# Stacked fp32r scores, a slot pipeline over all heads, and a fused maximum in three attention stages

**Profiler page.** One profiled execution on the slowest core, in us unless ns is written; L12 is line 12 of the kernel. 1 busy time (PEld: TensorE's weight loads), 2 busy tenths in 40 slices (PEclk: granted clock), 3 DMA queues, 4 the chain that ended last, 5 costly groups with the idle time before them and its releaser, 6 DMA issues. The chain is left out here.

```text
span 2923.5 us, 40558 instructions
## 1 busy us (share of the span) xinstructions
PE 2296.0 (79%) x11552; PEld 1807.6 (62%) x11552; DVE 1591.0 (54%) x4140; ACT 1322.2 (45%) x4166; POOL 927.1 (32%) x1053
## 2 busy tenths in 40 slices
PE   3599989997469999999998973468991229999787
PEld 2477776665247777777787762456880217777666
DVE  3677762224346666776684235553334577766324
ACT  1355553331157666666674121464770105555321
POOL 0355550005233333333340000540007006555325
PEclk9999999997689999999999985788995559999788
DMA  5400012323300000000000100611543000000354
GB/s 211 164 25 25 25 38 89 93 89 116 123 0 1 1 1 1 1 1 1 1 1 28 48 25 2 252 54 45 161 147 103 16 15 23 5 1 1 122 164 140
DMA packets 95446, 172.41 MB, mean 59 GB/s; under 512 B 17875, under 2 KB 73135, under 8 KB 93625
## 3 DMA queue, kind: packets, MB, share of 16 engines
q1 hardware_dynamic: 76856, 126.47, 12.7%
q0 software_dynamic: 18432, 44.05, 4.8%
HBM read 111.76 MB, written 65.01 MB: 60 GB/s over the span
## 5 line engine op out<-in xcount | busy, mean ns | idle before, releaser
L1222 POOL TENSOR_TENSOR a_s<-a_s,a_rinv 128x128 f32<-128x128 f32 (+1 forms) x512 | 243.3, 505 | 263.5 <-DVE a_rinv L1398 259.5
L1349 ACT ACTIVATE a_s<-a_s,a_nmax 128x128 f32<-128x128 f32 (+1 forms) x512 | 227.7, 446 | 181.5 <-DVE a_nmax L1392 177.2
L851 POOL DMA_INDIRECT f_yg<-y,l_slot x128 | 126.3, 987 | 383.8 <-issue 366.6
L1789 POOL TENSOR_TENSOR a_rcos<-a_qk,a_cos 128x1280 f32<-128x1280 f32 x32 | 93.2, 2911 | 403.8 <-ACT a_qk L1963 403.8
L211 POOL DMA_INDIRECT xg<-all_xn,l_slot_d x192 | 194.0, 1011 | 39.3 <-issue 39.3
L605 DVE TENSOR_TENSOR e_hid<-e_gate,e_pG 128x128 f32<-128x128 f32 (+1 forms) x192 | 59.3, 309 | 234.5 <-ACT e_gate L580 234.5
L1288 PE MATMUL a_pv<-a_pT,a_v 128*128 128x256 f32 x512 | 161.1, 397 | 17.8 <-ACT a_pT L1359 17.8
L2063 DVE SCALAR_TENSOR_TENSOR a_s<-a_pS,all_cmask 128x384 f32<-128x384 f32 x128 | 71.4, 558 | 172.9 <-PE a_pS L1870 172.9
L1268 PE MATMUL a_ring<-a_kT,a_qT 128*128 128x256 f32 x512 | 163.4, 403 | 0.0
L1392 DVE TENSOR_REDUCE a_nmax<-a_s 128x1 f32<-128x128 f32 (+1 forms) x512 | 156.7, 348 | 8.8
L1388 DVE SCALAR_TENSOR_TENSOR a_s<-a_ring,all_cmask 128x384 f32<-128x384 f32 x256 | 139.9, 547 | 25.0 <-PE a_ring L1268 22.5
(11 more groups left out here) (289 smaller groups left out, 6481.5 us busy)
## 6 DMA issues: line engine op xcount, KB each, us to landing
e_xs<-xg SPq DMA_DIRECT2D x176, 128.0 KB, 2.2
y<-e_ys SPq DMA_DIRECT2D x176, 128.0 KB, 1.7
l_wres<-in_L_resident SPq DMA_DIRECT2D x3, 4224.0 KB
xg<-blank_zeros SPq DMA_DIRECT2D x4, 3072.0 KB
s_w<-in_L_bank SPq DMA_DIRECT2D x32, 384.0 KB, 4.0
l0e_wres<-in_L_resident SPq DMA_DIRECT2D x4, 2432.0 KB
f_w<-in_L_bank SPq DMA_DIRECT2D x16, 448.0 KB, 3.2
f_w<-in_L_shared SPq DMA_DIRECT2D x14, 448.0 KB, 3.7
```

Source lines behind the costliest of these rows:

```text
L851: nc.gpsimd.indirect_dma_start(out=yg[i % GR][:, :], out_offset=None, in_=y, in_offset=bass.IndirectOffsetOnAxis(ap=slot[:, t, j:j + 1], a ...
L1222: last = nc.gpsimd.tensor_tensor(rows, rows, rinv[:, h, t:t + 1].broadcast_to([P, hi - lo]), ALU.mult)
L1349: last = nc.scalar.activation(s[:, h % SLOTS, lo:hi], s[:, h % SLOTS, lo:hi], ACT.Exp, bias=nmax[:, h % SLOTS, t:t + 1], accum_out=rsum[:, ...
```

**Starting point.**

| | us |
|---|---|
| median of 3 runs | 2926.12 (2922.68 to 2927.64) |
| the profiled execution | 2925.24 |
| its span, first to last instruction | 2923.5 |
| attention of layer 0 (`a0`) | 94.56 to 432.75: 338.19 |
| attention of layer 1 (`a1`) | 783.76 to 1570.08: 786.32 |
| attention of layer 3 (`a3`) | 2393.66 to 2734.87: 341.21 |

**Reference program.**

```
H = 16; d_head = D // H                      # D = 256, d_head = 16
Q = (X @ Wq.T + bq).reshape(B, S, H, d_head) * scale
K = (X @ Wk.T + bk).reshape(B, S, H, d_head) * scale     # scale * scale = 1/4
V = (X @ Wv.T + bv).reshape(B, S, H, d_head)
scores = jnp.where(causal, einsum('bqhd,bkhd->bhqk', Q, K), -inf)
out = einsum('bhqk,bkhd->bqhd', softmax(scores), V).reshape(B, S, D)
return out @ Wo.T + bo
```

**Patch.**

**Scores.** Queries and keys are projected for 512 tokens (two batches) at a time, in four pieces of 128 features (q, q, k, k; L1283 of the new code) straight from `xT` into one PSUM bank `pj`. ACT adds the bias and rounds the piece to fp32r (`hi`), DVE writes what is left (`lo`); SP stores both to a DRAM buffer `qk_rows` and loads them back as stacks of 48 rows for each head: (hi, lo, hi) of q against (hi, hi, lo) of k, at partitions 0 and 64. A head's scores are then one fp32r matmul with 48 rows per span instead of an fp32 one with 128. The masked copies of k, `heads` and `xb` are gone.

**Pipeline.** The loop over batches is gone; all 128 heads run in one unrolled row of slots. In slot s PE does the scores of head s+4, then a piece if one is due, the transposes of head s, value projections or an output if due, and the values of head s−1. For heads 32c to 32c+31 the pieces of the next 32 heads are due in slots 32c+8, +11, +14 and +17; the first four are done ahead of all. `pv` and `oT` are double, `ring` has two banks. Values are projected per half of the features, with the bias added in DVE's copy; the output bias is added to `x` once, on POOL.

**Maximum.** In all three attentions one tensor_tensor_reduce per query tile adds the mask to the scores in PSUM, multiplies by minus the scale and keeps the row minimum, which is the negated maximum; the exponential then has scale −1. In layer 1 `s_read` is gone and PE may refill the bank after `max_ready`.

The diff, cut:

```diff
...
-        heads = sp.sb("heads", [P, HC])
-        bkh = sp.sb("bkh", [P, HS])
-        xb = sp.sb("xb", [P, KD, SEQ])
-        qT = sp.sb("qT", [P, KD, SEQ])
-        kT = sp.sb("kT", [P, HS, SEQ])
...
+        hi = [sp.sb(f"hi{i}", [P, CHUNK], F32R) for i in range(2)]
+        lo = [sp.sb(f"lo{i}", [P, CHUNK], F32R) for i in range(2)]
+        stack = [[sp.sb(f"{n}s{i}", [P, HC // 2, SEQ], F32R) for i in range(2)] for n in "qk"]
...
+                def store(i):
+                    c, n, k = PIECES[i]
+                    for part, ready, tiles, out in ((0, hi_ready, hi, hi_out), (1, lo_ready, lo, lo_out)):
+                        sync.wait_ge(ready, i + 1)
+                        sync.dma_start(qk_rows[n, part, k * P:(k + 1) * P, c * CHUNK:(c + 1) * CHUNK],
+                                       tiles[i % 2][:, :].bitcast(F32)).then_inc(out[i % 2], 16)
+
+                def load(b, half):
+                    c = b // 2
+                    for i in range(2):
+                        sync.wait_ge(hi_out[i], 16 * 2 * (c + 1))
+                        sync.wait_ge(lo_out[i], 16 * 2 * (c + 1))
+                    after(sync, s_done, HS * b + HC * (half - 1))
+                    for n, parts in ((0, (0, 1, 0)), (1, (0, 0, 1))):
+                        for odd in range(2):
+                            for j, part in enumerate(parts):
+                                rows = qk_rows[n, part, half * P:(half + 1) * P, b * SEQ:(b + 1) * SEQ].rearrange(
+                                    "(a o d) t -> o d a t", o=2, d=DH)[odd]
+                                at = 64 * odd + DH * j
+                                sync.dma_start(stack[n][half][at:at + DH, :, :].bitcast(F32), rows).then_inc(stacked[half], 16)
+
+                for i in range(4):
+                    store(i)
+                for c in range(NC):
+                    load(2 * c, 0)
+                    load(2 * c, 1)
+                    if c == 0:
+                        for to, of, loaded in resident:
+                            sync.dma_start(to, of).then_inc(loaded, 16)
+                    load(2 * c + 1, 0)
+                    if c + 1 < NC:
+                        for i in range(4 * c + 4, 4 * c + 8):
+                            store(i)
+                    load(2 * c + 1, 1)
...
+                pool.wait_ge(w_in, 16 * 8)
+                nc.gpsimd.tensor_tensor(const["x"][:, :, :], const["x"][:, :, :],
+                                        bob[:, :].unsqueeze(1).broadcast_to([P, NT, D]), ALU.add).then_inc(bo_added, 1)
...
+                def piece(i):
+                    c, n, k_out = PIECES[i]
+                    after(pe, hi_ready, i)
+                    after(pe, lo_ready, i)
+                    after(pe, v_ready, sent["values"])
+                    sent["pieces"] = i + 1
+                    for k in range(KD):
+                        last = nc.tensor.matmul(pj[:, :], wts[("wq", "wk")[n]][:, k, k_out * P:(k_out + 1) * P],
+                                                xT[:, k, c * CHUNK:(c + 1) * CHUNK], start=(k == 0), stop=(k == KD - 1))
+                    last.then_inc(piece_done, 1)
...
-                def scores(b, h):
-
-                    if h >= 4:
-                        pe.wait_ge(s_read, b * HS + (h - 3))
-                    c = h // HC
-                    nc.tensor.matmul(ring[h % 4][:, 0:P], qT[:, c, 0:P], kT[:, h, 0:P], start=True, stop=True)
-                    nc.tensor.matmul(ring[h % 4][:, P:SC], qT[:, c, P:SEQ], kT[:, h, :],
-                                     start=True, stop=True).then_inc(s_done, 1)
...
+                def scores(H):
+                    b, h = divmod(H, HS)
+                    half, a, r = h // HC, h % HC // 2, 64 * (h % 2)
+                    if h % HC == 0:
+                        pe.wait_ge(stacked[half], 16 * 12 * (b + 1))
+                    after(pe, max_ready, H - 1)
+                    q, k = (stack[n][half][r:r + ST, a, :] for n in range(2))
+                    nc.tensor.matmul(ring[H % 2][:, 0:P], q[:, 0:P], k[:, 0:P], start=True, stop=True)
+                    nc.tensor.matmul(ring[H % 2][:, P:SC], q[:, P:SEQ], k[:, :], start=True, stop=True).then_inc(s_done, 1)
...
+                def round_piece(i):
+                    n, k = PIECES[i][1:]
+                    act.wait_ge(piece_done, i + 1)
+                    after(act, hi_out[i % 2], 16 * (i // 2))
+                    after(act, lo_ready, i - 1)
+                    nc.scalar.activation(hi[i % 2][:, :], pj[:, :], ACT.Identity,
+                                         bias=bias[n][:, k:k + 1]).then_inc(hi_ready, 1)
...
+                def rest_piece(i):
+                    n, k = PIECES[i][1:]
+                    dve.wait_ge(hi_ready, i + 1)
+                    after(dve, lo_out[i % 2], 16 * (i // 2))
+                    nc.vector.scalar_tensor_tensor(out=lo[i % 2][:, :], in0=pj[:, :], scalar=bias[n][:, k:k + 1],
+                                                   in1=hi[i % 2][:, :], op0=ALU.add, op1=ALU.subtract).then_inc(lo_ready, 1)
...
-                def maxima(b, h):
-
-                    dve.wait_ge(turned, b * HS + (h + 1))
-                    dve.wait_ge(s_done, b * HS + (h + 1))
-                    nc.vector.scalar_tensor_tensor(out=s[:, h % SLOTS, :], in0=ring[h % 4][:, 0:SC], scalar=scale,
-                                                   in1=cmask[:, :], op0=ALU.mult, op1=ALU.add).then_inc(s_read, 1)
-                    dve.wait_ge(s_read, b * HS + (h + 1))
-                    for t, (lo, hi) in enumerate(spans):
-                        last = nc.vector.tensor_reduce(nmax[:, h % SLOTS, t:t + 1], s[:, h % SLOTS, lo:hi], AX_X,
-                                                       ALU.max, negate=True)
...
+                def maxima(H):
+                    j = H % RING
+                    dve.wait_ge(s_done, H + 1)
+                    after(dve, turned, H + 1 - RING)
+                    for t, lo_, hi_ in spans:
+                        last = nc.vector.tensor_tensor_reduce(s[:, j, lo_:hi_], ring[H % 2][:, lo_:hi_],
+                                                              const["cmask"][:, lo_:hi_], op0=ALU.add, scale=-scale,
+                                                              scalar=3.0e38, op1=ALU.min, accum_out=nmax[:, j, t:t + 1])
                     last.then_inc(max_ready, 1)
...
                     n, j = H // GQ, H % GQ
                     dve.wait_ge(s_done, H + 1)
                     after(dve, pT_done, H - 3)
-                    nc.vector.scalar_tensor_tensor(out=s[j][:, :], in0=pS[:, 0:SC], scalar=scale,
-                                                   in1=const["cmask"][:, :], op0=ALU.mult, op1=ALU.add).then_inc(s_read, 1)
-                    dve.wait_ge(s_read, H + 1)
                     for t, (lo, hi) in enumerate(spans):
-                        last = nc.vector.tensor_reduce(nmax[j][:, t:t + 1], s[j][:, lo:hi], AX_X, ALU.max, negate=True)
+                        last = nc.vector.tensor_tensor_reduce(s[j][:, lo:hi], pS[:, lo:hi], const["cmask"][:, lo:hi],
+                                                              op0=ALU.add, scale=-scale, scalar=3.0e38, op1=ALU.min,
+                                                              accum_out=nmax[j][:, t:t + 1])
                     last.then_inc(max_ready, 1)
                     dve.wait_ge(g_done, H + 1)
...
```

More of the change, by code:

```diff
@@ L1186, in attention_small @@
+        scaled = sp.sem("scaled")
         turned = sp.sem("turned")
@@ L1189, in attention_small, with after, piece_at, batch_at @@
         pv_done = sp.sem("pv_done")
-        inv_ready = sp.sem("inv_ready")
         o_ready = sp.sem("o_ready")
-        scaled = sp.sem("scaled")
-        v_zeroed = sp.sem("v_zeroed")
         out_done = sp.sem("out_done")
         added = sp.sem("added")
-        ident, ones, cmask = const["ident"], const["ones"], const["cmask"]
-        spans = ((0, P), (P, SC))
-        def batches(eng, run):
-            with eng.Fori(0, NB - 1) as b:
-                run(b, True)
-            run(NB - 1, False)
+        ident = const["ident"]
+        spans = ((0, 0, P), (1, P, SC))
+        PIECES = [(c, n, k) for c in range(NC) for n in range(2) for k in range(KD)]
+        def after(eng, sem, value):
+            if value > 0:
+                eng.wait_ge(sem, value)
+        def piece_at(slot):
+            c, left = divmod(slot + LEAD, 2 * HS)
+            return 4 * c + left // 3 if left % 3 == 0 and left < 12 and 0 <= c < NC else None
+        def batch_at(slot, ahead):
+            b, left = divmod(slot + ahead, HS)
+            return b if left == 0 and 0 <= b < NB else None
+        SLOTS_ALL = range(-LEAD, NH + 4)
         with nc.Block() as block:
@@ L1303, in run, with output @@
-                def run(b, more):
-                    for h in range(HS):
-                        if h + AHEAD < HS:
-                            scores(b, h + AHEAD)
-                        turn(b, h)
```

(52 more changed lines are left out.)

278 lines of the change are left out of this document (112 added, 166 removed).

**After the run.** The edit saved 1.7% of the run time.

The changed kernel takes 2873.41 us (median of 4 runs, 2868.05 to 2879.12) against 2924.4: a ratio of 0.983, with a 95% interval of 0.980 to 0.986. It gains 51 us where 136 were forecast.

What follows compares the result with a forecast made beforehand. PE bounds the small attentions, with POOL as the floor once PE gets cheaper. Stages of 270.4 and 260.9 us plus 6 each gave −136 together, mixed attention 0: 2925.2 − 136 = 2789, median 2790 us, range 2735 to 2892.

Steps and rivals of the forecast that it cites:

- The sum: Small attentions: weights, start, 3.8 us to transposes, body 218.4 (206 before stalls), tail: layer 0 270.4, layer 3 260.9.
- A head is then 0.22 + 0.33 + 0.65 = 1.20 us on PE: Small attentions, PE time per head after the change: scores 0.22 us, three transposes 0.33, values 0.65; 1.64 before.
- The sign that the prediction named: Small attentions: first score matmul to first transpose of a slot near 0.22 us, and 32 heads in about 55 us.
- POOL's floor: Small attentions: scaling and dispatch on POOL take 1.55 us a head, 49.6 per 32 heads, which counts for the last 32.
- Rival A: Small attentions: scores in fp32r no cheaper than in fp32, +47 us a stage, 2884 us; chance 0.10.
- Each of three times costs about 3.2 us: Small attentions: PE waits in slot 20 for stacked halves coming through DRAM, three times a stage, 10 us in all.
- From the weights to the first scores: Start of a small attention: four pieces through one bank, store, twelve issues and landing, 27.5 us against 9.3 before.
- rival B: SP's queue sets the pace: 56 DMAs per 32 heads at 1.24 us, some +50 us a stage, 2890 us; chance 0.10.
- Mixed attention 0: Mixed attention: DVE's 144.7 us of waiting covers fused maxima and later bank release; change 0, ends −10 and +15 us.
- The resident weights, 7 us in layer 0: Layer 0's attention: 10 MB for the experts stand ahead of the stacks of batch 1, priced at 7 us.
- rival C: Slower than before: fused operation dear on DVE, at 1.0 us each stages of 383 and 380, 3010 us; chance 0.07.
- The 3% of loss between PE and POOL: Small attentions: two engines within 5% lose a little to each other each slot, 3% of the body, 6 us a stage.

Runs made afterwards that it cites:

- the early load: Changed kernel with SP loading the odd batch's second-half stacks behind the first of the four stores, not the last: 2832.35 us, ratio 0.970.

**Why the prediction was wrong.**

**The sum held for 128 rows; for 48 it didn't.** The step that failed is "A head is then 0.22 + 0.33 + 0.65 = 1.20 us on PE". It took 0.33 and 0.65 over from a stream in which all matmuls have 128 rows, and put the change to 48 rows and back at nothing. That change costs 0.34 us a head, and a head is 1.56. With 128 rows the sum is right to 0.02 us (1.22), though its parts shift by up to 0.1: scores 0.32, transposes 0.32, values 0.58. The sign that the prediction named, 0.22 from the first score matmul to the first transpose, came out at 0.42, and 32 heads took 72.6 us (2404.83 to 2477.45, the stall in it) where 55 were said. Over 128 heads the error is some 45 us a stage, less 4 that the sum had lost to POOL's floor in the last 32 heads. By the isolated gap of the Trainium skill, "TensorE: Matmul & The Clock Gate", section "Back-to-back issue gap", the head would have been 1.15 (an estimate), farther from the 1.22 than the row's 1.20. The Trainium skill's rule on tiling modes, cited above, speaks against this change and was not weighed. Rival A's 2884 us came near the measured time, but its reason, that fp32r is no cheaper than fp32, is wrong: 48 rows in fp32r take 0.43 us a head less than 48 in fp32 (1.56 and 1.99).

**The stalls were right, their price wasn't.** "Each of three times costs about 3.2 us": three waits of 2.8 to 3.1, at slot 20, as said. What the step left out is that PE, after standing still 2.8 us, works on at half clock for 9.65 us: 13.5 us in layer 3 on top of the 8.5 of waits (measured by taking the stalls out), 5.7 in layer 0. The earlier trace rows had shown a stage start at half clock, and the sum used it there alone.

**Right.** From the weights to the first scores 27.5 was said, and 26.25 came (2374.57 to 2400.82 in layer 3); to the first transposes 3.8, and 4.0 came. Weights 6.3: 6.4 from the first transfer's issue (2368.17), which is where the stage began before; the stage windows after begin 1.0 us later, with DVE's first instruction. Issues at 0.42 us: twelve take 5.5, 0.46 each, and rival B is out; only behind the resident weights do six take 6.9. Mixed attention 0: −4 in the profiles, and no difference in the time of the run that changes it alone. The resident weights, 7 us in layer 0: PE waits 6.7 us there for stacks that come behind them, and two slots at half clock follow. The fused maximum with its reads was 0.93 and is 0.64, below even the lower end, so rival C is out; DVE is busy 149 us where 190 were said.

**The sum again, layer 3.** 260.9 said, 309.4 measured, 48.5 more: slots +45 − 4; half clock behind stalls +13.5; half clock over the first slots some +3 (6.77 us at 0.50); and −2 at the start. The −7 that are left to 48.5 were not measured term by term: the stalls were 8.8 for 10, and the last 32 heads came out shorter than 1.56 us a slot would make them. The 3% of loss between PE and POOL (6 us a stage), for which no row of before stood, had no counterpart in the change: PE never waits for POOL there. With 128 rows alone the kernel takes 2812, and with the early load and the resident weights at the end of the queue as well 2772, where the forecast was 2790: the gain that was missing lay in these two places. That the stages then come near their forecast (261.6 and 261.7, where 270.4 and 260.9 plus 6 each were said) is in part luck. The forecast holds 10 us of stalls, and in layer 0 7 for the resident weights, which this version doesn't have; in their place the 128 heads take 217.8 us from the first transposes to the last, 12 more than the 206 of the sum, and 8.2 of these PE waits for POOL. So two engines that are this close do lose to each other, and the margin for it was a little small.

**What to carry to other kernels.**

Price a matmul by its neighbours: a short matmul on fewer rows can cost more in changes than it saves, and either zero rows up to 128 or grouping all short matmuls of a step (side by side on separate rows) gets the time back. A stall of PE can have a second price in the clock behind it, here larger than the stalls in one stage and smaller in the other; so look for what is queued ahead of the transfer that PE waits for. When two engines show the same period, relieve one of them before naming the bound.

**What the runs showed of the hardware that was not expected.**

- Going from matmuls of 128 rows to 48 and back costs 0.34 us in fp32r and 0.35 in fp32, about 0.17 us a change if both cost alike.
- Two matmuls of 48 rows at partitions 0 and 64 run side by side: scores of two heads in 0.43 us, of one in 0.42.
- Behind PE's 2.81 us without work in layer 3 the granted clock was 0.51, for 9.65 busy us; it fell behind the other two stalls there too. With fp32 scores the slots stayed at nearly twice their length for up to 14 in a row, and what held the clock down there is open.
- The fused maximum overlaps its own read-out: 0.29 and 0.42 us for 128 and 256 columns, with the next one starting 0.22 and 0.34 us after.
